# A recommendation head on one core: softmax chain at the seam of two halves, join of the last expert, unread products

## The chip, the cores and the metric

The kernel runs on one core of one Trainium2 chip. The metric is the time of one execution on the device in microseconds (us); the median of three runs of the kernel before is 606.93 us.

## The reference

512 samples with 64 rows of 768 numbers each are pooled by a masked softmax, and the pooled features go through a gate and eight experts:

```python
mask = x.sum(-1) != 0
scores = jnp.where(mask, jnp.einsum('bld,d->bl', x, aw), -jnp.inf)
p = jax.nn.softmax(scores, axis=-1)
feature = jnp.einsum('bl,bld->bd', p, x)                     # [512, 768]
g_h = relu(einsum('bd,hdk->bhk', feature, gW1) + gb1)        # 4 heads, 384 wide
gate = softmax(einsum('bhk,hke->bhe', g_h, gW2) + gb2)[b, D] # 8 experts
h1 = relu((einsum('bd,edk->ebk', feature, eW1) + eb1) * inv1 + bn1_b)
h2 = relu((einsum('ebk,eko->ebo', h1, eW2) + eb2) * inv2 + bn2_b)
rep = einsum('be,ebo->bo', gate, h2)
out = softmax((einsum('bo,hoc->bhc', rep, hW) + hb)[b, D])   # [512, 2]
```

x is 100 MB, the weights are 66 MB, all of it float32.

## The kernel before

**Halves, rounds, tiles.** The samples are cut into two halves (`NCH` = 2 chunks of 256). x is read in 32 rounds of eight tiles; a tile is 128 rows by 768. The first 16 rounds (`FIRST_ROUNDS`) belong to the first half. A ring in SBUF holds four rounds. SyncE (SP) issues four loads a round, two tiles each, at most four of them in flight, and waits for ring space through `feat_added` (`load_round`, L327).

**What happens to a round.** VectorE multiplies each tile with `aw` and sums it (`score_tiles`, L617). ScalarE sums the rows for the mask (`sum_rows`, L421). Once all eight tiles are done: VectorE masks (`mask_scores`, L623 and L627), TensorE turns the scores (`turn_scores`, L892), VectorE takes the maximum (`softmax_max`, L632), ScalarE the exponential (`softmax_exp`, L428), VectorE normalises (`softmax_norm`, L638 and L640), TensorE turns the probabilities (`turn_probs`, L896), ScalarE places them in a window (`place_probs`, L439), and TensorE adds p times x into `feat_ps` (`add_features`, L914, 32 instructions a round). Every engine works in the order of its program. The steps of round r stand between the tiles of round r + 1, at places that are written out by hand in each engine's loop. Round 16 belongs to the second half, but its eight tiles stand in the first loop, so that round 15's steps have tiles to stand between.

**From the features to the experts.** After 16 rounds ScalarE and VectorE copy `feat_ps` (`copy_rows`, L444 and L646), TensorE turns it (`turn_features`, L927), ScalarE writes the high parts and VectorE the remainders (`features_hi`, L449; `features_lo`, L652). Matrices are multiplied as three products of high and low parts (L852 to L854). A weight piece (a *unit*, 384 rows by 384 columns) is loaded by GpSimd into a ring of four (L386), its high part made by ScalarE (`split_hi`, L406) and its low part by VectorE (`split_lo`, L605). There are 112 units, one in each *slot* of a second loop: gate weights, then eight experts, first for one half, then for the other. The three first experts of the first half use a plain float32 product for their second layer (L883). A slot is a third of an x round: each slot takes up to three tiles of the second half, and the steps of the round before stand at fixed thirds. `SLOT_THIRD` says with which third slot 0 begins: before with the first third of round 17. GpSimd's first two pieces wait for the first load of round 15, the next two for its last load (L370 to L373). `set_params` (L756 to L777) unpacks biases, scales and small weights out of PSUM, and stands behind the features on VectorE.

**The joining of experts.** A gate column is spread over the partitions by a product (`gate_broadcast`, L938, after the unit in the slot behind `pick_gate`). `add_expert` multiplies the three tiles of an expert's output by it (L693) and adds them to `rep` (L697). After the last expert of a half `head_logits` (L960) multiplies with the heads' weights, `head_pick` (L702 to L710) picks a sample's head, `head_exp` (L525) and `head_norm` (L714, L715) make the softmax, and SP stores the result (L358).

The loop of VectorE up to the seam, and what follows it:

```python
for r in range(FIRST_ROUNDS + 1):
    max_at, norm_at = (2, 3) if r == FIRST_ROUNDS else (3, 5)
    score_tiles(r, range(0, 1))
    if r:
        mask_scores(r - 1)
    score_tiles(r, range(1, max_at))
    if r:
        softmax_max(r - 1)
...
split_lo(0)
split_lo(1)
copy_rows(1)
for g in range(2):
    features_lo(1, g)
set_params()
```

Of the kernel before, what the change touches and what calls it, by code (L numbers as in the profile page):

```python
# [9 lines left out]
ALU = mybir.AluOpType  # L10
# [3 lines left out]
P = 128  # L14
# [14 lines left out]
WIN = 30  # L29
LOW = 32  # L30
# [6 lines left out]
def rec_kernel(nc, x, D, aw, gW1, gb1, gW2, gb2, eW1, eb1, bn1_g, bn1_b, eW2, eb2, bn2_g, bn2_b, hW, hb, out):  # L37
# [16 lines left out]
    with ExitStack() as ctx:  # L54
# [92 lines left out]
        SLOT_THIRD = THIRDS * (FIRST_ROUNDS + 1)  # L147
# [80 lines left out]
        logit_ps = turn_ps[:, CHUNK:2 * CHUNK]  # L228
        gate_bc = turn_ps[:, 0:CHUNK]
# [57 lines left out]
        rep_added = sem("rep_added")  # L287

# [38 lines left out]
        def _(sp):  # L327
            def load_round(r):
                if r >= RING_ROUNDS:

                    sp.wait_ge(feat_added, r + 1 - RING_ROUNDS)
# [30 lines left out]
        def _(pool):  # L362
# [5 lines left out]
            for u in range(SLOTS):  # L368
                c, kind, q, half = UNITS[u]
                if u in (0, 2):  # L370

                    r = FIRST_ROUNDS - 1
                    pool.wait_ge(x_loaded[r % RING_ROUNDS][0 if u == 0 else CG - 1], x_count(r))  # L373
# [22 lines left out]
        def _(act):  # L396
# [132 lines left out]

            for r in range(FIRST_ROUNDS + 1):  # L530

                exp_at, place_at = (2, 4) if r == FIRST_ROUNDS else (4, 7)
                sum_rows(r, range(0, exp_at))
                if r:
                    softmax_exp(r - 1)
                sum_rows(r, range(exp_at, 5 if place_at > 5 else place_at))
                if r == BLOCK_ROUNDS + 1:
                    copy_rows(0)
                sum_rows(r, range(5, place_at))
                if r:  # L540
                    place_probs(r - 1)
                sum_rows(r, range(place_at, ROUND_TILES))
                if r == BLOCK_ROUNDS + 1:
                    for g in range(2):
                        features_hi(0, g)
            split_hi(0)
            split_hi(1)
            copy_rows(1)
# [3 lines left out]
            for s in range(SLOTS):  # L552
# [20 lines left out]
                if third == 1 and r <= ROUNDS:  # L573
# [9 lines left out]
        def _(dve):  # L583
# [468 lines left out]
```

## Time and profile before

| what | value |
|---|---|
| median of three runs | 606.93 us (606.55 to 607.15) |
| the profiled execution's own time | 607.16 us |
| its span, first to last instruction | 605.4 us |
| TensorE (PE) busy | 516.6 us, 85% |
| VectorE (DVE) busy | 483.5 us, 80% |
| ScalarE (ACT) busy | 454.7 us, 75% |
| chain that ended last | PE 53%, DMA 24%, DVE 13%, issue 5%, ACT 5% |
| moved from HBM | 167.32 MB, 276 GB/s over the span |

Shares of the whole span mix stages that have different limits: the loads, VectorE and TensorE take turns. So the stages are read one by one. Matmuls overlap, and their ends are modelled: busy time on PE is an upper bound. The product spacing is seen from starts, not from durations. The time of the runs is 1.8 us longer than the span of the profiled execution; a change of the span is taken as a change of the time.

### The profile page before, as it was taken

How to read it: one execution, taken by the hardware profiler on the slowest of the kernel's cores; microseconds unless marked ns; L12 is line 12 of the kernel's file. 1: busy time of each engine (PE TensorE's matmuls, PEld its weight loads, DVE VectorE, ACT ScalarE, POOL GpSimd, SP SyncE). 2: the span in 40 equal slices, each digit the busy share in tenths (PEclk: the TensorE clock that was granted, in tenths of full speed). 3: DMA queues.
4: the chain of work that ended last, by engine and by line, in shares of the span. 5: the costliest groups of instructions: out<-in, count | busy, mean ns of one | idle time of the engine just before them, and what ended most of it. 6: DMA issues, size and time to landing. Idle time of an engine off the chain costs nothing.

```text
span 605.4 us, 11281 instructions
## 1 busy us (share of the span) xinstructions
PE 516.6 (85%) x4191; PEld 415.8 (69%) x4191; DVE 483.5 (80%) x961; ACT 454.7 (75%) x1007; POOL 81.1 (13%) x118
## 2 busy tenths in 40 slices
PE   0376564875699999999999989999999999999994
PEld 0111121211688888778878778889999999999994
DVE  6989999996899989879999997565376666657663
ACT  5989999997699899879998985455545665665651
POOL 0000000000110220201111111111211222222200
PEclk9967888767699999999999999999999999999998
DMA  8999999999999999999999744455555665666510
GB/s 315 401 363 401 401 401 401 379 405 404 402 388 375 355 387 386 348 370 326 329 370 356 272 132 125 153 168 163 180 158 156 178 183 190 170 188 191 167 69 0
DMA packets 52338, 168.05 MB, mean 278 GB/s; under 512 B 4796, under 2 KB 5040, under 8 KB 52284
## 3 DMA queue, kind: packets, MB, share of 16 engines
q1 hardware_dynamic: 36012, 100.88, 43.9%
q0 software_dynamic: 16128, 66.07, 33.6%
q8 instruction: 33, 0.54, 0.4%
q10 hardware_dynamic: 144, 0.39, 0.2%
q14 instruction: 21, 0.17, 0.1%
HBM read 167.32 MB, written 0.00 MB: 276 GB/s over the span
## 4 chain that ended last, share of the span: by engine, by line
PE 53%; DMA 24%; DVE 13%; issue 5%; ACT 5%; SPq 0%; ACTq 0%; DVEq 0%
DMA xring<-in_r_x_dram 24%; PE z_ps L852 14%; PE z_ps L853 14%; PE z_ps L854 14%; DVE prod_out L617 6%; DVE wlo L605 4%; PE feat_ps L914 4%; PE z_ps L883 4%; ACT copy_out L421 2%; ACT whi L406 2%; DVE h_hi L673 1%; DVE h L693 1%; PE turn_ps L947 0%; PE turn_ps L960 0%; DVE h_lo L675 0%
## 5 line engine op out<-in xcount | busy, mean ns | idle before, releaser
L617 DVE CUSTOM_DVE_ANT_0 prod_out<-xring,aw_bc 128x768 bf16<-128x768 f32 x256 | 233.3, 947 | 11.0 <-DMA xring<-in_r_x_dram 10.4
L421 ACT ACTIVATE copy_out<-xring 128x768 bf16<-128x768 f32 x256 | 212.7, 832 | 13.5 <-DMA xring<-in_r_x_dram 12.6
L852 PE MATMUL z_ps<-feat_hi,whi 128*128 128x256 f32 x720 | 207.4, 288 | 1.5 <-DVE feat_lo L652 1.2
L605 DVE TENSOR_TENSOR wlo<-wraw,whi 128x1152 fp32r<-128x1152 f32 x106 | 143.4, 1354 | 77.4 <-ACT whi L406 76.1
L853 PE MATMUL z_ps<-feat_lo,whi 128*128 128x256 f32 x720 | 204.7, 284 | 0.0
L854 PE MATMUL z_ps<-feat_hi,wlo 128*128 128x256 f32 x720 | 204.6, 284 | 0.0
L406 ACT ACTIVATE whi<-wraw 128x1152 fp32r<-128x1152 f32 x106 | 122.7, 1158 | 61.3 <-PE z_ps L854 61.3
L852 PEld LDWEIGHTS z_ps<-feat_hi,whi 128*128 128x128 f32 x720 | 139.1, 193 | 3.2 <-DVE feat_lo L652 1.6
L853 PEld LDWEIGHTS z_ps<-feat_lo,whi 128*128 128x128 f32 x720 | 139.2, 193 | 0.0
L854 PEld LDWEIGHTS z_ps<-feat_hi,wlo 128*128 128x128 f32 x720 | 139.0, 193 | 0.0
L914 PE MATMUL feat_ps<-xring,pwin 128*32 128x384 f32 x1024 | 116.8, 595 | 20.4 <-ACT pwin L439 20.3
L457 ACT ACTIVATE h<-z_ps,bias,scale 128x256 f32<-128x256 f32 x144 | 78.8, 560 | 38.0 <-PE z_ps L854 37.0
L386 POOL DMA_DIRECT2D wraw<-in_L_rec_eW_dram x90 | 67.3, 748 | 258.1 <-DVE wlo L605 251.4
L914 PEld LDWEIGHTS feat_ps<-xring,pwin 128*32 128x32 f32 x1024 | 31.7, 123 | 70.4 <-issue 44.7
L852 PE MATMUL z_ps<-h_hi,whi 128*128 128x256 f32 x234 | 66.8, 285 | 2.3 <-DVE h_lo L675 1.4
L853 PE MATMUL z_ps<-h_lo,whi 128*128 128x256 f32 x234 | 66.2, 283 | 0.0
L854 PE MATMUL z_ps<-h_hi,wlo 128*128 128x256 f32 x234 | 66.2, 283 | 0.0
L421 ACT ACTIVATION_READ_ACCUMULATOR copy_out<-xring 128x1 f32 x256 | 48.0, 188 | 0.0
L852 PEld LDWEIGHTS z_ps<-h_hi,whi 128*128 128x128 f32 x234 | 44.9, 192 | 2.9 <-issue 1.6
L853 PEld LDWEIGHTS z_ps<-h_lo,whi 128*128 128x128 f32 x234 | 44.9, 192 | 0.0
L854 PEld LDWEIGHTS z_ps<-h_hi,wlo 128*128 128x128 f32 x234 | 44.9, 192 | 0.0
L892 PEld LDWEIGHTS soft_ps<-ident,masked 128*8 128x8 f32 x32 | 2.7, 83 | 47.5 <-issue 25.9
(97 smaller groups left out, 331.6 us busy)
## 6 DMA issues: line engine op xcount, KB each, us to landing
xring<-in_r_x_dram SPq DMA_DIRECT2D x128, 768.0 KB, 8.1
wraw<-in_L_rec_eW_dram POOLq DMA_DIRECT2D x90, 576.0 KB, 4.5
wraw<-in_L_rec_gW_dram POOLq DMA_DIRECT2D x16, 576.0 KB, 5.8
w2raw<-in_L_rec_eW_dram POOLq DMA_DIRECT2D x6, 576.0 KB, 5.6
aw_bc<-in_L_rec_aw_dram ACTq DMA_DIRECT2D x1, 384.0 KB, 5.6
w2raw<-in_L_rec_gW_dram SPq DMA_DIRECT2D x1, 48.0 KB
h<-in_L_rec_eb_dram SPq DMA_DIRECT2D x1, 24.0 KB
h<-in_L_rec_bn_g_dram SPq DMA_DIRECT2D x1, 24.0 KB
```

The lines of the kernel that those rows point to most:

```text
L386: pool.dma_start(wraw[:, raw_slot(u), :, :], src).then_inc(w_loaded[raw_slot(u)], 16)
L406: nc.scalar.activation(whi[:, split_slot(u), :, :], wraw[:, raw_slot(u), :, :], ACT.Copy).then_inc(hi_ready, 1)
L421: nc.scalar.activation(copy_out[:, t % 2, :], xring[:, r % RING_ROUNDS, j, i, :], ACT.Copy, accum_out=rowsum[:, r % 2, t:t + 1]).then_inc( ...
L457: ins = nc.scalar.activation(dest, src, ACT.Relu, bias=bias[:, col:col + 1], scale=scale[:, col:col + 1])
L605: nc.vector.tensor_tensor(wlo[:, split_slot(u), :, :], wraw[:, raw_slot(u), :, :], whi[:, split_slot(u), :, :].bitcast(F32), ALU.subtract) ...
L617: nc.vector.tensor_tensor_reduce(out=prod_out[:, t % 2, :], in0=xring[:, r % RING_ROUNDS, j, i, :], in1=aw_bc[:, :], scale=1.0, scalar=0.0 ...
L673: nc.vector.tensor_copy(h1_hi[:, ks, :], h1[:, ks, :]).then_inc(h1_hi_ready, 1)
L852: nc.tensor.matmul(psum_tile, w_hi, a_hi, start=first, stop=False)
L853: nc.tensor.matmul(psum_tile, w_hi, a_lo, start=False, stop=False)
L854: return nc.tensor.matmul(psum_tile, w_lo, a_hi, start=False, stop=last)
L883: last = nc.tensor.matmul(z, w2raw[:, half, k, cols], h1[:, kk, :], start=(kk == 0), stop=(kk == KT - 1))
L914: last = nc.tensor.matmul(feat_ps[32 * j:32 * j + 32, half, 0:DM // 2], pwin[:, 2 * j + i, at:at + 32], xring[:, r % RING_ROUNDS, j, i, DM ...
```

## The change

It has four parts. (1) The first loops run over 16 rounds instead of 17. Round 15's mask, maximum, exponential, normalisation and placement come directly behind its own tiles; `set_params` stands between mask and maximum, the weight splits of units 0 and 1 between the later steps, and then three tiles of round 16 (its first third) ahead of `copy_rows`. The other five tiles of round 16 go into slots 0 and 1, and all later rounds stand two slots later. (2) GpSimd's first two pieces wait for the third load of round 15, and SP holds round 16's loads until these two pieces have landed. (3) From round 12 (`BUSY_FROM`) to 15, TensorE makes products of the identity with itself that nobody reads: three after turning the probabilities, and nine (two in round 15) after adding the features. (4) The last expert is multiplied and added tile by tile, `head_logits` takes each tile as it comes and writes to two other PSUM banks, and `head_pick` treats both groups of samples in one operation where it can.

```diff
+BUSY_FROM = 12
...
-        SLOT_THIRD = THIRDS * (FIRST_ROUNDS + 1)
+        SLOT_THIRD = THIRDS * FIRST_ROUNDS + 1
...
+        out_ps = [soft_ps[:, 0:2 * H], feat_ps[:, 0, 0:2 * H]]
...
             def load_round(r):
+                if r == FIRST_ROUNDS:
+                    for u in range(AHEAD):
+                        sp.wait_ge(w_loaded[u], 16)
...
-                    pool.wait_ge(x_loaded[r % RING_ROUNDS][0 if u == 0 else CG - 1], x_count(r))
+                    pool.wait_ge(x_loaded[r % RING_ROUNDS][CG - 2 if u == 0 else CG - 1], x_count(r))
...
-            for r in range(FIRST_ROUNDS + 1):
-                exp_at, place_at = (2, 4) if r == FIRST_ROUNDS else (4, 7)
-                sum_rows(r, range(0, exp_at))
+            for r in range(FIRST_ROUNDS):
+                sum_rows(r, range(0, 4))
                 if r:
                     softmax_exp(r - 1)
...
+            softmax_exp(FIRST_ROUNDS - 1)
             split_hi(0)
+            place_probs(FIRST_ROUNDS - 1)
             split_hi(1)
+            sum_rows(FIRST_ROUNDS, to_score(0))
             copy_rows(1)
...
-                if third == 1 and r <= ROUNDS:
+                if third == 1 and FIRST_ROUNDS < r <= ROUNDS:
                     softmax_exp(r - 1)
...
+            def add_last():
+                c, q = NCH - 1, E - 1
+                dve.wait_ge(gate_bc_ready, E * NCH)
+                for m in range(HT):
+                    dve.wait_ge(z_read, tiles(panel_of(c, "c", q), m))
+                    nc.vector.tensor_tensor(h2[:, m, :], h2[:, m, :], gate_bc, ALU.mult).then_inc(last_gated, 1)
+                    dve.wait_ge(last_gated, m + 1)
+                    if m == 0:
+                        dve.wait_ge(rep_added, E * NCH - 1)
+                    nc.vector.tensor_tensor(rep[:, m, :], rep[:, m, :], h2[:, m, :], ALU.add).then_inc(last_added, 1)
...
                 for b in range(CB):
-                    link(nc.vector.tensor_tensor(osel[:, b, :, :],
-                                                 logit_ps[:, 8 * b:8 * b + 2 * H].rearrange("p (h c) -> p h c", c=2),
-                                                 hb_bc[:, :, :], ALU.add))
-                    link(nc.vector.tensor_tensor(osel[:, b, :, :], osel[:, b, :, :],
-                                                 head_is[:, CB * c + b, :].unsqueeze(2).to_broadcast([P, H, 2]),
-                                                 ALU.mult))
-                    link(nc.vector.tensor_reduce(ol[:, b, :], osel[:, b, :, :].rearrange("p h c -> p c h"),
-                                                 AX.X, ALU.add))
+                    last = nc.vector.tensor_tensor(osel[:, b, :, :], out_ps[b].rearrange("p (h c) -> p h c", c=2),
+                                                   hb_bc[:, :, :], ALU.add)
+                link(last)
+                link(nc.vector.tensor_tensor(osel[:, :, :, :], osel[:, :, :, :],
+                                             head_is[:, CB * c:CB * c + CB, :].unsqueeze(3).to_broadcast([P, CB, H, 2]),
+                                             ALU.mult))
+                link(nc.vector.tensor_reduce(ol[:, :, :], osel[:, :, :, :].rearrange("p b h c -> p b c h"), AX.X, ALU.add))
                 nc.vector.tensor_reduce(omax[:, :], ol[:, :, :], AX.X, ALU.max, negate=True).then_inc(omax_ready, 1)
...
-            for r in range(FIRST_ROUNDS + 1):
+            for r in range(FIRST_ROUNDS):
...
+            mask_scores(FIRST_ROUNDS - 1)
+            set_params()
+            softmax_max(FIRST_ROUNDS - 1)
+            softmax_norm(FIRST_ROUNDS - 1)
             split_lo(0)
             split_lo(1)
+            score_tiles(FIRST_ROUNDS, to_score(0))
             copy_rows(1)
             for g in range(2):
                 features_lo(1, g)
-            set_params()
...
-            add_expert(NCH - 1, E - 1)
+            add_last()
...
-                for b in range(CB):
-                    for m in range(HT):
-                        last = nc.tensor.matmul(logit_ps[:, 8 * b:8 * b + 2 * H], rep[:, m, P * b:P * b + P],
-                                                hW_m[:, m, :, :], start=(m == 0),
-                                                stop=(m == HT - 1))
+                pe.wait_ge(feat_ready, 2 * NBLK)
+                if c == 0:
+                    pe.wait_ge(rep_added, E)
+                for m in range(HT):
+                    if c:
+                        pe.wait_ge(last_added, m + 1)
+                    for b in range(CB):
+                        last = nc.tensor.matmul(out_ps[b], rep[:, m, P * b:P * b + P], hW_m[:, m, :, :],
+                                                start=(m == 0), stop=(m == HT - 1))
...
+            def keep_busy(n):
+                for _ in range(n):
+                    nc.tensor.matmul(z_ps[:, ZB - 1, 0:P], ident[:, :], ident[:, :], start=True, stop=True)
...
             for r in range(FIRST_ROUNDS):
                 turn_probs(r)
+                if r >= BUSY_FROM:
+                    keep_busy(3)
...
                 add_features(r, r + 1 if r + 1 < FIRST_ROUNDS else None)
...
+                if r >= BUSY_FROM:
+                    keep_busy(9 if r + 1 < FIRST_ROUNDS else 2)
```

## Rows read from the trace of the kernel before

**Rows 1.** Page, DMA issues: issuer, count, KB each, median us from issue to landing.

```profile
xring<-in_r_x_dram SPq DMA_DIRECT2D x128, 768.0 KB, 8.1
wraw<-in_L_rec_gW_dram POOLq DMA_DIRECT2D x16, 576.0 KB, 5.8
```

**Rows 2.** Timeline of VectorE at the seam: start, duration, instruction, count [idle before].

```profile
137.49 0.95 DVE L617 CUSTOM_DVE_ANT_0 prod_out<-xring,aw_bc 128x768 bf16<-128x768 f32 x1
...
140.11 0.96 DVE L617 CUSTOM_DVE_ANT_0 prod_out<-xring,aw_bc 128x768 bf16<-128x768 f32 x1 [1.66 <-DMA xring<-in_r_x_dram]
...
140.99 0.17 DVE L623 TENSOR_SCALAR penalty<-rowsum 128x8 f32<-128x8 f32 x1
...
142.16 0.27 DVE L632 TENSOR_REDUCE neg_max<-soft_ps 8x2 f32<-8x128 f32 x1
...
151.50 2.63 DVE L605 TENSOR_TENSOR wlo<-wraw,whi 128x1152 fp32r<-128x1152 f32 x2 [1.00 <-ACT whi L406]
154.04 0.55 DVE L646 COPY rows<-feat_ps 128x384 f32<-128x384 f32 x1
156.20 1.20 DVE L652 TENSOR_TENSOR feat_lo<-z_ps,feat_hi 128x384 fp32r<-128x384 f32 x2 [1.61 <-ACT feat_hi L449]
157.32 0.25 DVE L758 COPY gW_sb<-turn_ps 128x96 f32<-128x96 f32 x1
...
159.19 0.17 DVE L776 COPY bias<-h 128x12 f32<-128x12 f32 x1
```

**Rows 3.** Timeline of TensorE at the seam.

```profile
129.23 2.79 PE L914 MATMUL feat_ps<-xring,pwin 128*32 128x384 f32 x16 [0.98 <-ACT pwin L439]
...
145.37 2.79 PE L914 MATMUL feat_ps<-xring,pwin 128*32 128x384 f32 x32 [0.46 <-ACT pwin L439]
154.74 1.54 PE L927 MATMUL z_ps<-ident,rows 128*128 128x128 f32 x6 [6.58 <-DVE rows L646]
157.46 0.58 PE L852 MATMUL z_ps<-feat_hi,whi 128*128 128x256 f32 x1 [1.17 <-DVE feat_lo L652]
```

**Rows 4.** Windows: stretch, length, busy us of each engine, granted clock, DMA share, GB/s.

```profile
148.10:154.70 6.60, 0.06 (x4) 0.00 (x0) 5.37 (x9) 4.70 (x9) 0.81 (x2) 0.81 1.03 400
157.40:162.40 5.00, 4.94 (x23) 4.95 (x24) 4.86 (x22) 2.94 (x7) 0.32 (x1) 0.50 1.03 406
...
186.00:280.00 94.00, 93.91 (x771) 76.06 (x770) 81.45 (x182) 83.16 (x204) 15.38 (x21) 1.00 0.99 367
280.00:360.00 80.00, 75.51 (x671) 62.47 (x669) 79.31 (x157) 74.47 (x173) 12.78 (x18) 1.00 0.83 297
```

**Rows 5.** Timeline of all engines in the tail.

```profile
595.17 0.28 PE L938 MATMUL turn_ps<-gateT,pick 128*128 128x256 f32 x1
595.38 0.56 ACT L457 ACTIVATE h<-z_ps,bias,scale 128x256 f32<-128x256 f32 x1 [0.51 <-PE z_ps L854]
596.07 0.95 DVE L693 TENSOR_TENSOR h<-h,turn_ps 128x768 f32<-128x768 f32 x1 [4.34 <-ACT h L457]
597.06 0.96 DVE L697 TENSOR_TENSOR rep<-rep,h 128x768 f32<-128x768 f32 x1
598.07 1.55 PE L960 MATMUL turn_ps<-hW_sb,rep 128*128 128x8 f32 x12 [2.62 <-DVE rep L697]
599.66 0.17 DVE L702 TENSOR_TENSOR osel<-turn_ps,hb_bc 128x8 f32<-128x8 f32 x1 [1.64 <-PE turn_ps L960]
...
601.04 0.30 ACT L525 ACTIVATE oexp<-ol,omax 128x2 f32<-128x2 f32 x1 [5.11 <-DVE omax L710]
```

**Rows 6.** Timeline of ScalarE at the seam.

```profile
150.32 2.20 ACT L406 ACTIVATE whi<-wraw 128x1152 fp32r<-128x1152 f32 x2
```

**Rows 7.** Timeline of GpSimd: the issues of the first four weight pieces.

```profile
129.42 1.23 POOL L386 DMA_DIRECT2D wraw<-in_L_rec_gW_dram x2 [127.96 <-DMA xring<-in_r_x_dram]
136.87 1.05 POOL L386 DMA_DIRECT2D wraw<-in_L_rec_gW_dram x2 [6.21 <-DMA xring<-in_r_x_dram]
```

**Rows 8.** Waits of SP's DMA queue from 240 to 265 us: us in total, times, longest.

```profile
SPq L337 <- PE feat_ps L914: 13.5, 2, 8.1
SPq L335 <- DMA xring<-in_r_x_dram: 3.4, 1, 3.4
```

More of the change, by code:

```diff
@@ L287, in rec_kernel @@
         rep_added = sem("rep_added")
+        last_gated = sem("last_gated")
+        last_added = sem("last_added")
         out_logits = sem("out_logits")
@@ L527, in head_exp @@
                 last.then_inc(oexp_ready, 1)
-            for r in range(FIRST_ROUNDS + 1):
-                exp_at, place_at = (2, 4) if r == FIRST_ROUNDS else (4, 7)
-                sum_rows(r, range(0, exp_at))
+            for r in range(FIRST_ROUNDS):
+                sum_rows(r, range(0, 4))
                 if r:
                     softmax_exp(r - 1)
-                sum_rows(r, range(exp_at, 5 if place_at > 5 else place_at))
+                sum_rows(r, range(4, 5))
                 if r == BLOCK_ROUNDS + 1:
                     copy_rows(0)
-                sum_rows(r, range(5, place_at))
+                sum_rows(r, range(5, 7))
                 if r:
                     place_probs(r - 1)
-                sum_rows(r, range(place_at, ROUND_TILES))
+                sum_rows(r, range(7, ROUND_TILES))
                 if r == BLOCK_ROUNDS + 1:
@@ L779, in _ @@
             dve.wait_ge(aw_loaded, 16)
-            for r in range(FIRST_ROUNDS + 1):
-                max_at, norm_at = (2, 3) if r == FIRST_ROUNDS else (3, 5)
+            for r in range(FIRST_ROUNDS):
                 score_tiles(r, range(0, 1))
@@ L785, in _ @@
                     mask_scores(r - 1)
-                score_tiles(r, range(1, max_at))
+                score_tiles(r, range(1, 3))
                 if r:
@@ L791, in _ @@
                         features_lo(0, g)
-                score_tiles(r, range(max_at, norm_at))
+                score_tiles(r, range(3, 5))
                 if r:
@@ L796, in _ @@
                     copy_rows(0)
-                score_tiles(r, range(norm_at, ROUND_TILES))
+                score_tiles(r, range(5, ROUND_TILES))
                 if r == BLOCK_ROUNDS + 2:
@@ L819, in _ @@
                     mask_scores(r - 1)
-                if third == 1 and r <= ROUNDS:
+                if third == 1 and FIRST_ROUNDS < r <= ROUNDS:
                     softmax_max(r - 1)
-                if third == 2 and r <= ROUNDS:
+                if third == 2 and FIRST_ROUNDS < r <= ROUNDS:
                     softmax_norm(r - 1)
@@ L952, in head_logits @@
             def head_logits(c):
-                pe.wait_ge(rep_added, E * (c + 1))
-                pe.wait_ge(gateT_ready, NCH)
-                if c:
-                    pe.wait_ge(gated_ready, E * NCH)
-                for b in range(CB):
-                    for m in range(HT):
-                        last = nc.tensor.matmul(logit_ps[:, 8 * b:8 * b + 2 * H], rep[:, m, P * b:P * b + P],
-                                                hW_m[:, m, :, :], start=(m == 0),
-                                                stop=(m == HT - 1))
+                pe.wait_ge(feat_ready, 2 * NBLK)
[7 more added lines that the diff above has]
+                                                start=(m == 0), stop=(m == HT - 1))
                 last.then_inc(out_logits, 1)
@@ L1020, in _ @@
                     turn_scores(r - 1)
-                if third == 2 and r <= ROUNDS:
+                if third == 2 and FIRST_ROUNDS < r <= ROUNDS:
                     turn_probs(r - 1)
```

## The prediction

> **What bounds the kernel now.** I read the page's list of transfers first, then the stages as windows, then the seam between the halves engine by engine, then the tail. Up to about 137 us the x loads set the pace: four in flight, 8.1 us each, so a round of four loads takes about 8.1 us [rows 1]. The seam follows. VectorE starts the last tile of round 15 at 137.49, and the first expert product starts at 157.46 [rows 2, 3]: 20 us in which TensorE does little. The reader should see why. Round 15's softmax runs between the tiles of round 16, the first of which comes only after 1.66 us of waiting for a load, at 140.11; its feature products start at 145.37 and are over by 148.2, yet the copy that needs them is at 154.04, behind the rest of round 16 and two weight splits [rows 2, 3]. From 148.10 to 154.70 TensorE has 0.06 us of work; the next windows find it at half clock, 0.50 from 157.40 to 162.40 [rows 4]. From 186 to 280 TensorE is busy 93.91 of 94 us, from 280 to 360 VectorE 79.31 of 80 [rows 4]; after that TensorE again. The tail is a chain from 595.38 to the end [rows 5].
>
> **The seam, step by step.** All times are on the trace of before.
>
> A tile costs VectorE 0.88 (140.11 to 140.99) [rows 2], so the last tile of round 15 ends at 138.4, and the mask, two operations of 0.17, at 138.75. set_params now stands here and no longer after the features: 157.32 to 159.3, 1.95 us [rows 2], with nothing beside it on VectorE that could hide it. The max starts at 140.7. In before, max to first feature product took 142.16 to 145.37, 3.21, with one tile in between [rows 2, 3]: without it 2.33. ScalarE now issues a weight split of 1.10 (2.20 for two) [rows 6] between exp and placement; it runs beside the normalisation and the turn, and I add 0.15 for its end: products at 143.2, over at 145.9 by the 2.79 of 145.37 [rows 3].
>
> These products are not what ends last. ScalarE has the second split after the placement (143.15 to 144.25); VectorE subtracts (1.32, half of 2.63) [rows 2] to 145.6, scores three tiles of round 16 to 148.2 and only then copies. From that copy to the first expert product it was 3.42 (154.04 to 157.46), with six turns of 1.54 at half clock in it [rows 2, 3]; at full clock the turns halve, and part of that lies beside ScalarE's reads, so 3.0 to 3.4; I take 3.1, as the clock should still be up there. Start: **151.3 instead of 157.46, 6.2 us earlier.** Lower bound: 151.1. Upper bound, if a product queue or a load is late: 155.
>
> *What has to be in time.* The last four x loads of the half no longer share with round 16's. GpSimd waits for the third load of round 15, not its first, so the first two weight pieces go out some 4 us after 129.42 [rows 7]. A gW1 piece lands 5.8 us after issue [rows 1]: by 139.5, before ScalarE's split at 141.6. SP holds round 16, and everything behind it in its queue (all later x loads), until these two landed: about 139. Two round-16 loads, beside the other two pieces, need at most 8.1: by 147.1, and the third tile, which needs the second load, is due at 147.3. So this gate is hidden by a hair; if it is late, it costs what it is late, 0 to 2. Later x loads are behind by about the same, but at 240 to 265 SP waits 13.5 us for ring space and only 3.4 for loads [rows 8]: the ring is full, and the lag vanishes.
>
> *The unread products.* Price: 16 instructions of 384 columns take 2.79 at half clock, four side by side [rows 3], so 0.70 for 384 columns, 0.23 for 128; two instructions a product: 0.47 at half clock, 0.23 at full. Twelve a round are 2.8 at full clock, on top of 2.79 of features and 0.5 of turns: 6.1 of the round's 8.1, hidden. At half clock it would be 11.7, not hidden (a rival). What they buy: the 5.0 us at 0.50 after 157.40 do 2.5 us of work, so up to 2.5 [rows 4]. But the copy at 148.2 leaves TensorE without work from 146.4 (two products after the features) to 148.9 and again before the first unit. In before 6.6 idle us cost the clock. I take 0.5 back, bounds 0 and 2.5.
>
> *Two slots less lead.* Five tiles of round 16 move into the slots, and rounds 16 to 31 stand two slots later against the experts. TensorE's own work in the slots stays the same. The VectorE-bound stage lost at most 4.5 us against TensorE in 80 (75.51 busy) [rows 4]; by the code it is 19 slots long and becomes 21: 0.5, bounds 0 and 1.0. The first five slots now carry 13 tiles and five splits, 18 us of VectorE, but no feature products to give TensorE other work: I put 0.5 there, bounds 0 and 2.
>
> **The tail.** The broadcast of the last gate is the last product, at 595.17 [rows 5], and add_last waits for it before any tile. So its first two tiles do not run under the products; they start at about 595.5, not at 596.07. 768 columns cost 0.95 and 1152 cost 1.32 [rows 2, 5], hence about 0.46 for 256 against 0.32 for a plain third; six of them with hand-overs of 0.04 end at 598.2, where the old pair ended at 598.05. The Trainium skill ("VectorE: DVE Perf Modes", the section on the TRN2 errata) says that VectorE operations from SBUF pay a fixed extra time per instruction, so many small pieces cost more than one; by that the splitting gives up some 0.8 us, by a plain third nothing. The rows agree: 0.46, not 0.32. What is gained: of the head's 1.55 us [rows 5] only the last third, 0.5, comes after the last sum: 1.0. head_pick goes from seven operations (599.66 to 601.04, 0.2 each) [rows 5] to five, one pair without a hand-over: 0.5. Minus 0.1 for the later sum: **1.4**, bounds 0.8 and 2.3 (if the pieces cost a plain third).
>
> **Sum.** -6.2 (start) -0.5 (clock) +0.5 +0.5 (slots) -1.4 (tail) = -7.1. The profiled execution took 607.16, 0.23 over the median of 606.93; so 599.8 against the median.
>
> **Rivals.**
> 1. *The clock stays up through the seam.* For it: TensorE has work in nearly all of the time up to 146. Against: two idle stretches behind. It gives 2.0 more: 597.8. The Trainium skill ("TensorE: Matmul & The Clock Gate", Part 1) says that the half clock is the default and that activity releases it; by that the products should lift it. The trace agrees in direction: 0.50 after the idle stretch, full later.
> 2. *The seam is shorter, but by half.* Round 16's second load comes late, since SP sent it late, or nine products at half clock stand in front of the last turn (4.2 instead of 2.1); the start is near 154.5: -3.0, no clock, +1.0 for the slots, -1.4 for the tail: -3.4, 603.5. For it: the margin of 0.2 us above.
> 3. *Slower: the products hold TensorE's queue.* In rounds 12 to 15 the clock stays at half, a round needs 11.7 us against 8.1, and the last turn is 3 x 3.6 = 11 us late, so the start is at 162.3, 4.8 after before's; with +1.0 for the slots and -1.4 for the tail 611.3. It decides where the products and features of a round exceed 8.1 us at the granted clock. Against: the 32 feature products at 145.37 already run at full clock, twice as fast as those at 129.23 [rows 3], and after fewer products than now.
> 4. *Nothing arrives but the tail*: VectorE's stage from 280 swallows the earlier start, 605.5. Against: from 186 to 280 VectorE is busy 81.45 of 94 us [rows 4], so it can come to that stage earlier.
>
> **Chances.** Forecast 0.60, rival 1 0.17, rival 2 0.14, rival 3 0.03, rival 4 0.04, something between no change and this 0.02. The range 596.8 to 603.2 holds the first two with the bounds of their terms and about half of rival 2. A measurement of this kernel tells 0.2%, 1.2 us, from no change. Rival 4 stands on that edge, so half of it counts as the same. Faster 0.93, same 0.04, slower 0.03.
>
> **What would show it.** Right: the max of round 15 near 140.7 behind set_params; the copy of rows on VectorE near 148 right after three tiles; the first expert product near 151; the stages from 186 and from 280 with the same busy shares; six small operations on VectorE from about 595.5 before a shifted end, and four head instructions behind the last of them. Wrong: a first expert product after 154; VectorE waiting for a load before the third tile of round 16; turns of probabilities waiting behind unread products; unit 0 at full clock (then rival 1), or feature products of rounds 13 to 15 at half clock (then rival 3); or a stage from 280 that is longer than before by what the seam gave.

## The result, and the profile after

The changed kernel takes 601.12 us (median of four runs, 600.27 to 602.94) against 607.04 for the kernel before on the same chip: a ratio of 0.9906, 95% interval 0.9879 to 0.9933, 5.9 us less. Run again with the experiments it gave 602.39 against 607.45, 0.9920 (0.9906 to 0.9934), 5.1 us less. The forecast was 599.8, 7.1 less than the median of 606.93 that it started from; both medians lie in its range of 596.8 to 603.2, and the gain that it promised was too large by 1 to 2 us. A few single executions in these runs took far longer than the rest (1732 us in experiment 6, 1270 in experiment 9, where it is the profiled one, and 628 of the kernel before), and the ratios leave them out, so that a ratio need not be the quotient of the two medians beside it.

First the seam on VectorE, after (timeline; start, duration, instruction, idle before it). The tile is L627, the weight remainder L615, the copy L656.

```profile
137.16 0.94 DVE L627 CUSTOM_DVE_ANT_0 prod_out<-xring,aw_bc 128x768 bf16<-128x768 f32 x1
...
138.22 0.17 DVE L637 SCALAR_TENSOR_TENSOR masked<-penalty,score 128x8 f32<-128x8 f32 x1
138.31 0.25 DVE L779 COPY gW_sb<-turn_ps 128x96 f32<-128x96 f32 x1
...
140.19 0.17 DVE L797 COPY bias<-h 128x12 f32<-128x12 f32 x1
140.26 0.27 DVE L642 TENSOR_REDUCE neg_max<-soft_ps 8x2 f32<-8x128 f32 x1
...
142.34 1.36 DVE L615 TENSOR_TENSOR wlo<-wraw,whi 128x1152 fp32r<-128x1152 f32 x1 [0.59 <-ACT whi L415]
144.10 1.36 DVE L615 TENSOR_TENSOR wlo<-wraw,whi 128x1152 fp32r<-128x1152 f32 x1 [0.40 <-ACT whi L415]
145.38 0.95 DVE L627 CUSTOM_DVE_ANT_0 prod_out<-xring,aw_bc 128x768 bf16<-128x768 f32 x1
...
147.13 0.95 DVE L627 CUSTOM_DVE_ANT_0 prod_out<-xring,aw_bc 128x768 bf16<-128x768 f32 x1
...
148.01 0.55 DVE L656 COPY rows<-feat_ps 128x384 f32<-128x384 f32 x1
```

The same stretch on TensorE, after (L938 features, L1017 unread products, L951 turns, L876 the first expert product):

```profile
142.19 0.27 PE L920 MATMUL soft_ps<-ident,prob 128*128 128x128 f32 x1
142.30 0.83 PE L1017 MATMUL z_ps<-ident 128*128 128x128 f32 x6
143.06 2.79 PE L938 MATMUL feat_ps<-xring,pwin 128*32 128x384 f32 x32
145.78 0.71 PE L1017 MATMUL z_ps<-ident 128*128 128x128 f32 x4
148.71 1.54 PE L951 MATMUL z_ps<-ident,rows 128*128 128x128 f32 x6 [2.22 <-DVE rows L656]
151.42 0.58 PE L876 MATMUL z_ps<-feat_hi,whi 128*128 128x256 f32 x1 [1.17 <-DVE feat_lo L662]
```

Beside [rows 2, 3] the reader sees the order that the diff wrote down: mask, set_params, max, two remainders, three tiles, copy. The features are done at 145.8, and behind two unread products TensorE waits 2.22 us for the copy, as the tiles stand ahead of it. The first expert product comes at 151.42 instead of 157.46.

The clock, after (windows; columns as in rows 4):

```profile
124.90:146.40 21.50, 19.87 (x190) 12.04 (x181) 19.49 (x61) 17.51 (x50) 3.35 (x6) 1.00 0.91 346
146.40:148.70 2.30, 0.09 (x1) 0.02 (x1) 2.16 (x5) 1.48 (x4) 0.00 (x0) 1.00 1.05 420
151.40:155.60 4.20, 4.18 (x19) 4.18 (x20) 4.20 (x8) 2.90 (x7) 0.53 (x1) 0.50 1.02 402
155.60:186.00 30.40, 29.25 (x253) 27.11 (x252) 27.69 (x58) 29.08 (x66) 3.57 (x5) 1.00 1.03 396
...
349.95:352.25 2.30, 0.24 (x3) 0.08 (x2) 2.27 (x9) 2.30 (x6) 0.18 (x1) 1.00 0.56 128
353.60:357.00 3.40, 3.40 (x18) 3.40 (x17) 3.33 (x9) 3.36 (x9) 0.76 (x1) 0.50 0.53 146
```

It is at 2.4 GHz through the features of rounds 13 to 15 and stays there in the idle stretch; the half clock (1.2 GHz) comes right behind it, on the six turns, which take 1.54 us as before, and on the first unit. The last two lines are new: from 349.95 TensorE waits, at full clock, and at 353.6, when it has been at work again for 1.4 us, it falls to half for 3.4 us, in the middle of the experts. Before had nothing of the kind: 1.00 from 162.5 until the tail.

Where the difference grows and shrinks I take from the starts of the units. Each has nine products of the first kind (L852 before, L876 after; 18 of L883 or L907 in the plain ones), so every ninth start is a unit's first. At slots that are multiples of three both kernels have done the same number of rounds of features inside the slots, so the starts can be compared.

| first product of slot | before | after | difference |
|---|---|---|---|
| 0 | 157.5 | 151.4 | -6.0 |
| 1 | 163.0 | 156.6 | -6.4 |
| 6 | 182.9 | 177.2 | -5.7 |
| 27 | 279.3 | 273.5 | -5.8 |
| 42 | 348.8 | 343.4 | -5.4 |
| 45 | 363.8 | 359.9 | -3.9 |
| 111 | 591.9 | 588.2 | -3.7 |
| first exponential of the tail | 601.0 | 595.8 | -5.3 |
| end of the span | 605.4 | 600.5 | -4.9 |

(Slot 1 has the same place in both, since the first rounds of features follow later.) The profiled execution itself took 602.94, 2.5 over its span where before had 1.8: 0.7 of the missing gain lies outside the span, and this execution is the slowest of the four.

The tail, after (L715 and L719 multiply and add a tile, L985 head products, L724 the first picking operation, L534 the exponential):

```profile
591.30 0.28 PE L878 MATMUL z_ps<-h_hi,wlo 128*128 128x256 f32 x1
591.41 0.28 PE L962 MATMUL turn_ps<-gateT,pick 128*128 128x256 f32 x1
...
591.73 0.42 DVE L715 TENSOR_TENSOR h<-h,turn_ps 128x256 f32<-128x256 f32 x1 [3.76 <-PE turn_ps L962]
592.19 0.43 DVE L719 TENSOR_TENSOR rep<-rep,h 128x256 f32<-128x256 f32 x1
...
593.77 0.42 DVE L719 TENSOR_TENSOR rep<-rep,h 128x256 f32<-128x256 f32 x1
594.25 0.39 PE L985 MATMUL soft_ps<-hW_sb,rep 128*128 128x8 f32 x2 [0.18 <-DVE rep L719]
...
594.90 0.17 DVE L724 TENSOR_TENSOR osel<-soft_ps,hb_bc 128x8 f32<-128x8 f32 x1 [0.70 <-PE feat_ps L985]
...
595.78 0.29 ACT L534 ACTIVATE oexp<-ol,omax 128x2 f32<-128x2 f32 x1 [3.60 <-DVE omax L731]
```

VectorE's idle time ahead of the first piece is put down to the gate's product, 3.76, not to a tile. From the last product of the expert (595.05 before, 591.30 after) to the first exponential it is 4.48 us instead of 5.99.

### The profile page after: what moved, and what is told of

Read it like the earlier page. It is cut to its first block, busy times and chain, and to the rows that moved or that the text cites. A ratio compares the mean times of both kernels' runs of the same rounds, so it can differ in the third digit from the quotient of the medians.

```text
span 600.5 us, 11447 instructions
## 1 busy us (share of the span) xinstructions
PE 520.0 (87%) x4273; PEld 426.3 (71%) x4273; DVE 482.8 (80%) x961; ACT 455.3 (76%) x1007; POOL 81.3 (14%) x118
## 4 chain that ended last, share of the span: by engine, by line
PE 52%; DVE 23%; DMA 11%; issue 8%; ACT 4%; SPq 1%; ACTq 0%; DVEq 0%
DVE prod_out L627 15%; PE z_ps L876 14%; PE z_ps L877 14%; PE z_ps L878 14%; DMA xring<-in_r_x_dram 11%; PE feat_ps L938 4%; PE z_ps L907 4%; DVE wlo L615 3%; ACT copy_out L430 2%; ACT whi L415 1%; DVE h_hi L683 1%; DVE score L627 0%; SPq L356 0%; DVE h L703 0%; PE z_ps L1017 0%
## 5 line engine op out<-in xcount | busy, mean ns | idle before, releaser
L627 DVE CUSTOM_DVE_ANT_0 prod_out<-xring,aw_bc 128x768 bf16<-128x768 f32 x256 | 233.2, 947 | 6.9 <-DMA xring<-in_r_x_dram 6.3
L876 PE MATMUL z_ps<-feat_hi,whi 128*128 128x256 f32 x720 | 207.5, 288 | 2.5 <-DVE feat_lo L662 1.2
L878 PE MATMUL z_ps<-feat_hi,wlo 128*128 128x256 f32 x720 | 204.4, 284 | 0.0
L615 DVE TENSOR_TENSOR wlo<-wraw,whi 128x1152 fp32r<-128x1152 f32 x106 | 143.4, 1353 | 75.2 <-ACT whi L415 73.8
L876 PEld LDWEIGHTS z_ps<-feat_hi,whi 128*128 128x128 f32 x720 | 139.2, 193 | 4.0 <-DVE feat_lo L662 1.6
L878 PEld LDWEIGHTS z_ps<-feat_hi,wlo 128*128 128x128 f32 x720 | 138.8, 193 | 0.0
L938 PE MATMUL feat_ps<-xring,pwin 128*32 128x384 f32 x1024 | 109.7, 565 | 16.6 <-ACT pwin L448 16.5
L938 PEld LDWEIGHTS feat_ps<-xring,pwin 128*32 128x32 f32 x1024 | 31.1, 120 | 62.8 <-issue 40.3
L876 PE MATMUL z_ps<-h_hi,whi 128*128 128x256 f32 x234 | 67.6, 289 | 1.4 <-DVE h_lo L685 1.4
L878 PE MATMUL z_ps<-h_hi,wlo 128*128 128x256 f32 x234 | 66.9, 286 | 0.0
L876 PEld LDWEIGHTS z_ps<-h_hi,whi 128*128 128x128 f32 x234 | 45.5, 195 | 2.2 <-issue 2.2
L878 PEld LDWEIGHTS z_ps<-h_hi,wlo 128*128 128x128 f32 x234 | 45.6, 195 | 0.0
```

The lines of the kernel that those rows point to most:

```text
L615: nc.vector.tensor_tensor(wlo[:, split_slot(u), :, :], wraw[:, raw_slot(u), :, :], whi[:, split_slot(u), :, :].bitcast(F32), ALU.subtract) ...
L627: nc.vector.tensor_tensor_reduce(out=prod_out[:, t % 2, :], in0=xring[:, r % RING_ROUNDS, j, i, :], in1=aw_bc[:, :], scale=1.0, scalar=0.0 ...
L876: nc.tensor.matmul(psum_tile, w_hi, a_hi, start=first, stop=False)
L878: return nc.tensor.matmul(psum_tile, w_lo, a_hi, start=False, stop=last)
L938: last = nc.tensor.matmul(feat_ps[32 * j:32 * j + 32, half, 0:DM // 2], pwin[:, 2 * j + i, at:at + 32], xring[:, r % RING_ROUNDS, j, i, DM ...
```

## The experiments

All of them were run against the kernel before on the same chip, in five rounds. "Changed" is the changed kernel.

**1. Without the unread products.**

```diff
-BUSY_FROM = 12
+BUSY_FROM = 99
```

> The seam theory: the earlier start comes from the order of the steps, and the unread products are worth at most 1 us. Without them the feature products of rounds 14 and 15 fall to half clock in part; the last 32 of them then end up to 2.7 us later (145.8 to 148.5), which the copy on VectorE at 148.0 hides to all but 0.5. First expert product at 151.4 to 152.2, ratio to before 0.990 to 0.993, profiled span 600 to 602. The rival (the products carry the gain, by keeping the clock up to the first units): without them the first expert product comes after 153.5, or the gain against before falls to 3 us or less, ratio 0.995 or more.

601.76 against 607.50, ratio 0.9907 (0.9894 to 0.9921): the same as with them. Timeline of TensorE in this kernel:

```profile
137.35 2.79 PE L938 MATMUL feat_ps<-xring,pwin 128*32 128x384 f32 x16 [0.97 <-ACT pwin L448]
...
143.13 2.79 PE L938 MATMUL feat_ps<-xring,pwin 128*32 128x384 f32 x32 [0.48 <-ACT pwin L448]
148.99 1.04 PE L951 MATMUL z_ps<-ident,rows 128*128 128x128 f32 x6 [3.07 <-ACT rows L453]
151.27 0.58 PE L876 MATMUL z_ps<-feat_hi,whi 128*128 128x256 f32 x1 [1.23 <-DVE feat_lo L662]
```

The first half of round 14's features does run at half clock (16 in 2.79), but the last 32 are at full clock anyway, and the first expert product comes at 151.27. The first unit takes 5.9 us, 0.7 more than in the changed kernel. The turns, on the other hand, were at full clock here (1.04 us instead of 1.54), and counted from the second mask operation of round 15 (138.74 here, 138.22 there) the first expert product comes after 12.5 us instead of 13.2. In the time nothing of either can be told. The gain does not come from the unread products.

**2. The tail alone, on the kernel before.** The edits are those of part 4 of the change.

```diff
-            add_expert(NCH - 1, E - 1)
+            add_last()
...
-                pe.wait_ge(rep_added, E * (c + 1))
...
+                    if c:
+                        pe.wait_ge(last_added, m + 1)
```

> Only the join of the last expert and the head's picking, on the kernel before; seam as before. Sum of parts: 1.2 us less (last product to first exponential 5.9 in before, 4.4 after, of which 0.25 is a shifted last product), ratio 0.998. Rival (the split costs VectorE what the head gains, since add_last waits for the last gate): 0.3 us or less, ratio 0.9995 or more. First expert product unchanged at 157.4 to 157.6.

605.47 against 607.50, ratio 0.9971 (0.9961 to 0.9982), 1.8 us by the ratio. Last expert product (594.80) to first exponential (599.29): 4.49 us; first unit at 157.3, as before. The tail is worth 1.5 in the trace, and it stands by itself. The rest of the gain, 5.1 or 5.9 less these 1.8, belongs to the seam, that is to parts 1 and 2 of the change together; no run has the new order without the new waits of the loads (part 2), so their shares stay open.

**3. A bridge of products over the idle stretches of the seam.**

```diff
-                    keep_busy(9 if r + 1 < FIRST_ROUNDS else 2)
+                    keep_busy(9 if r + 1 < FIRST_ROUNDS else 11)
             turn_features(1)
+            keep_busy(5)
```

> Eleven instead of two products after the last features and five before the first unit, so that TensorE has no idle stretch over 0.6 us in the seam. If the idle stretches at 146.5 to 148.7 and 150.2 to 151.4 cost the clock, the first unit takes 3.3 us instead of 5.2 and the turns 0.8 instead of 1.5: first expert product at 150.7 to 151.4, second unit 2.0 to 2.8 us earlier than in the changed kernel, time 598.5 to 599.5 if nothing downstream takes it back. If ScalarE and VectorE bound the first five slots (the stall of 1.4 us in the fifth slot), the gain at the sixth slot is 1 us or less, time 600 to 601. If the clock does not depend on this (rival), the first unit still takes 5 us.

599.66 against 607.50, ratio 0.9873 (0.9860 to 0.9886). Windows of this kernel:

```profile
146.40:151.40 5.00, 4.64 (x38) 4.29 (x37) 3.65 (x10) 4.01 (x10) 0.25 (x1) 1.00 1.03 412
151.40:154.80 3.40, 3.38 (x28) 3.38 (x29) 3.40 (x6) 2.85 (x7) 0.53 (x1) 1.00 1.03 407
```

The first unit starts at 151.4 as before the bridge, takes 3.4 us at full clock, and the next starts at 154.8 instead of 156.6. The 1.8 us arrive: slot 6 is 1.8 earlier too (175.4), and slot 111 1.9 (586.3). So the first slots had room, and two products after the last features were too few. The run fills both idle stretches at once, so it doesn't tell which of the two cost the clock.

**4. The copy ahead of the tiles.**

```diff
             split_hi(1)
-            sum_rows(FIRST_ROUNDS, to_score(0))
+            sum_rows(FIRST_ROUNDS, to_score(0)[:1])
             copy_rows(1)
             for g in range(2):
                 features_hi(1, g)
+            sum_rows(FIRST_ROUNDS, to_score(0)[1:])
...
             split_lo(1)
-            score_tiles(FIRST_ROUNDS, to_score(0))
             copy_rows(1)
+            score_tiles(FIRST_ROUNDS, to_score(0)[:1])
             for g in range(2):
                 features_lo(1, g)
+            score_tiles(FIRST_ROUNDS, to_score(0)[1:])
```

> The copy of the features stands behind one tile of round 16 on ScalarE and ahead of all on VectorE; the other tiles come later, nothing else is changed. If the tile work ahead of the copy ends last (my step), the copy on VectorE moves from 148.0 to 145.8 to 146.0, and the first expert product from 151.4 to 149.0 to 149.5. What of the 2 us reaches the end is open: 1 to 2 us less than the changed kernel if the first slots have slack, 0 if VectorE and ScalarE bound them (then the fifth slot's stall grows from 1.4 to 3). Rival (the feature products or a load end last): the copy stays after 147.5.

599.76 against 607.50, ratio 0.9873 (0.9859 to 0.9886). The copy on VectorE, and the first expert product (now L878):

```profile
146.37 0.56 DVE L657 COPY rows<-feat_ps 128x384 f32<-128x384 f32 x1 [0.46 <-PE feat_ps L940]
```

```profile
149.36 0.39 PE L878 MATMUL z_ps<-feat_hi,whi 128*128 128x256 f32 x1 [1.23 <-DVE feat_lo L663]
```

What ended last was the tile work and not the features: now the copy waits for the features (0.46), and the first unit comes 2 us earlier, or 2.5 counted from the second mask operation (138.68 here). The edit also takes the wait for round 16's loads from in front of the copy; that no load held VectorE up there is seen in the changed kernel itself, whose three tiles follow each other without a wait. TensorE's idle stretches are shorter here, and in this execution the first unit ran at full clock (149.4 to 152.7), so part of the gain is the clock.

**5. The last gate ahead of the last unit.**

```diff
+                if s == SLOTS - 1:
+                    gate_broadcast(*PICK_SLOT[s - 1])
                 unit(s)
...
-                if s - 1 in PICK_SLOT:
+                if s - 1 in PICK_SLOT and s < SLOTS - 1:
                     gate_broadcast(*PICK_SLOT[s - 1])
```

> The last gate's broadcast stands ahead of the last unit on TensorE, not behind it. My step: the first two tiles of the last expert wait for that product alone. Then their four VectorE operations run under the last unit, only the third tile's two follow it, and from the last expert product to the first exponential it is 3.3 to 3.5 us instead of 4.5: 1.0 to 1.1 us less than the changed kernel. Rival (VectorE or the reading of the tiles is late anyway): 0.3 us or less.

601.40 against 607.66, ratio 0.9898 (0.9884 to 0.9911). Tail of this kernel, the last expert product, the third tile's multiplication and the exponential:

```profile
592.34 0.28 PE L878 MATMUL z_ps<-h_hi,wlo 128*128 128x256 f32 x1
...
593.25 0.42 DVE L715 TENSOR_TENSOR h<-h,turn_ps 128x256 f32<-128x256 f32 x1 [0.20 <-ACT h L466]
...
595.72 0.29 ACT L534 ACTIVATE oexp<-ol,omax 128x2 f32<-128x2 f32 x1 [2.50 <-DVE omax L731]
```

3.38 us instead of 4.48: 1.1 less, and the piece that ends last now waits for the tile (ACT h), not for the gate. In the trace the step is shown. The time (0.9898 beside 0.9906 and 0.9920) moves the same way but by less than the intervals can tell.

**6. The waits in the expert stage filled.**

```diff
+                if s in (31, 37, 43):
+                    tile = MT * (s // 2 + 1)
+                    pe.wait_ge(z_read, tile + 1 - ZB)
+                    for _ in range(5):
+                        nc.tensor.matmul(z_ps[:, tile % ZB, 0:P], ident[:, :], ident[:, :], start=True, stop=True)
                 if third == 2 and FIRST_ROUNDS < r <= ROUNDS:
                     turn_probs(r - 1)
```

> Five unread products (some 1.25 us) ahead of the turn of the probabilities in slots 31, 37 and 43, where TensorE waits 1.1 to 2.1 us for VectorE. If that wait, longer than the 1.3 us of before, is what costs the clock once in each profiled execution with the two-slot shift (1.5 us for the slot behind it), no stretch at half clock remains between 200 and 500 us, the stage of slots 26 to 46 takes 97.8 instead of 99.3, and the time falls by 1 to 1.5 us. If TensorE is the bound there after all, the products cost what they last: up to 3.8 us more. If the fall has nothing to do with the wait, it stays and nothing changes.

602.10 against 607.66, ratio 0.9900 (0.9884 to 0.9915); the profiled span is 598.8. The waits of TensorE between 260 and 375 us, in us in total, times and longest: first in the kernel before, then in the changed one, then in this one.

```profile
PE soft_ps L896 <- DVE prob L640: 4.5, 6, 1.3
```

```profile
PE soft_ps L920 <- DVE prob L650: 5.4, 4, 2.1
```

```profile
PE soft_ps L920 <- DVE prob L650: 2.3, 3, 1.0
```

And a window of this kernel around slots 36 to 45:

```profile
315.00:358.00 43.00, 41.02 (x366) 34.60 (x365) 42.62 (x84) 39.12 (x90) 6.46 (x9) 1.00 0.78 278
```

Behind the two-slot shift TensorE waits less often but longer for the probabilities, 2.1 instead of 1.3 us. With the products in those waits the clock stays at 1.00, and from the start of slot 27 to that of slot 48 it takes 98.2 us (273.1 to 371.3) instead of 99.3. The products cost nothing there. The median of the time shows none of it; the table behind experiment 10 gives a possible reason.

**7. set_params later.**

```diff
             mask_scores(FIRST_ROUNDS - 1)
-            set_params()
...
             copy_rows(1)
+            set_params()
...
-                    keep_busy(9 if r + 1 < FIRST_ROUNDS else 2)
+                    keep_busy(9 if r + 2 < FIRST_ROUNDS else 2)
```

> set_params stands between the copy of the features and their remainders on VectorE, where it waits 1.6 us anyway, and the products behind the features of round 14 are two instead of nine, so that the turn doesn't wait for them. If the 1.95 us of set_params are on the path as I put it, the first expert product comes 1.5 to 2 us earlier, at 149.4 to 149.9. If the loads of round 16 end last once the chain is shorter (they landed at 144.7 and 146.7), the copy comes at 147.6 instead of 148.0, and with 0.3 for the end of set_params the first expert product stays at 151.0 to 151.5.

602.41 against 607.66, ratio 0.9913 (0.9900 to 0.9927): no gain. ScalarE's first and third sum of round 16, and the first expert product:

```profile
145.44 0.84 ACT L430 ACTIVATE copy_out<-xring 128x768 bf16<-128x768 f32 x1 [2.23 <-DMA xring<-in_r_x_dram]
...
147.52 0.84 ACT L430 ACTIVATE copy_out<-xring 128x768 bf16<-128x768 f32 x1 [0.32 <-DMA xring<-in_r_x_dram]
```

```profile
151.89 0.58 PE L876 MATMUL z_ps<-feat_hi,whi 128*128 128x256 f32 x1 [1.75 <-DVE feat_lo L662]
```

In this execution all of the first half came some 0.7 us later (the second mask operation is at 138.94 instead of 138.22), so I count from there: 12.95 us to the first expert product instead of 13.20. The max comes 1.5 us sooner behind the mask (0.53 instead of 2.04), and the time goes into waiting for round 16's loads: 2.23 on ScalarE. The 1.95 us of set_params were on the path, but the load stands right behind them.

**8. Copy first, gate first and filled waits together.** The edits of 4, 5 and 6.

> The copy first (as in the fourth run), the last gate first and the filled wait together. If the three add up: first expert product at 149.4, no half clock in the stage of slots 26 to 46, 3.4 us from the last product to the exponential; span about 594.7, ratio to before 0.983 (0.981 to 0.985). If the filled wait costs instead, 0.986 or more.

598.70 against 607.66, ratio 0.9853 (0.9840 to 0.9867). From the last expert product (588.86) to the exponential (592.24) 3.38; no half clock in the stage; but 3.4 us of it in the first unit, which took 4.8, so the second unit stands 1.5 us worse against the first than in experiment 4. By their ratios 4, 5 and 6 are worth 2.4, 0.9 and 0.8 us against the changed kernel (mean of 0.9906 and 0.9920); 4.1 in all would be 0.9845, which lies in the measured interval; the shares of 5 and 6 taken alone are smaller than the intervals can tell.

**9. The joined kernel with a bridge.** Four products instead of two after the last features, five before the first unit.

```diff
-                    keep_busy(9 if r + 1 < FIRST_ROUNDS else 2)
+                    keep_busy(9 if r + 1 < FIRST_ROUNDS else 4)
             turn_features(1)
+            keep_busy(5)
```

> The three joined edits, with four instead of two products after the last features and five between the turn of the features and the first unit. The joined kernel had 3.4 us at half clock from 150.6 on, in its first unit, which took 4.8 us. If the two idle stretches ahead of it are what let the clock fall, the first unit takes 3.3 to 3.5 us, the second unit starts 1.3 to 1.5 us earlier against the first, and the time falls by about 1.3 us, ratio to before 0.982 to 0.984. If the products stand in the way of the turn or the first unit, the first expert product is up to 0.8 us later and nothing is gained.

598.57 against 607.45, ratio 0.9844 (0.9830 to 0.9858). The pair, with and without the bridge, was run again on one chip:

> The joined kernel with the bridge once more, since its profiled execution said nothing of the seam. As before: first unit 3.3 to 3.5 us if the idle stretches cost the clock; then 1.0 to 1.5 us less than the joined kernel beside it. If the products stand in the way, the first expert product is later by up to 0.8 us against the mask of round 15, and the two kernels are within 0.5 us.

> The joined kernel without the bridge, on the same chip as the run before it, for that comparison. Its first unit at half clock for 0 to 5 us, as the phase falls (4.8 us long in its first profile); no half clock in slots 26 to 46; ratio to before 0.984 to 0.987.

With the bridge 598.07, ratio 0.9845 (0.9831 to 0.9858); without it 598.00, ratio 0.9848 (0.9834 to 0.9861). In the profiles the bridge does what it should (first unit 149.1 to 152.4, no half clock from there to the tail), but without it the first unit was at full clock in this execution too (149.6 to 152.9). That execution paid elsewhere: half clock from 165.9 on, behind a wait of 1.88 us in slot 4, and slot 6 at 175.8 instead of 173.8; with the bridge the same wait, 1.87 us, was followed by no fall. In the median I can tell no difference. The joined kernel is faster than both the kernel before and the changed one (0.9848 beside 0.9906 and 0.9920, intervals apart).

**10. The changed kernel again.**

> The changed kernel once more, for a second profiled execution. If the fall to half clock in the stage of slots 26 to 46 comes with the two-slot shift and the wait of 2.1 us, it is there again, once, at slot 32, 38 or 44, and costs 1.5 us; if it was chance, it is not there and the profiled span is near 598.9. The seam: first expert product 13.3 to 13.5 us after the mask of round 15, first unit 5.1 to 5.9. The tail: 4.4 to 4.5 us from the last expert product to the first exponential.

602.39 against 607.45 (above). Half clock from 353.7 for 3.4 us, in slot 44, as in the first profile; slot 27 to slot 48 takes 99.3 again; the tail 4.48.

The profiled executions of this study, without that of experiment 9, for the expert stage:

| kernels | fall to half clock in the stage | start of slot 27 to start of slot 48, us |
|---|---|---|
| before, tail alone | none | 97.3 in both |
| changed (twice), bridge, copy first | one, in slot 44 | 99.3 in all four |
| no products, gate first, params late | one, in slot 38 | 98.2 in all three |
| filled wait, joined (twice), joined with bridge | none | 98.2 in all four |

Every execution with the shift and without the filling has one fall, and none of the others has one in these slots. Which wait it follows changes. TensorE's two long waits, first in the changed kernel, then in experiment 1, and the clock behind the first of them there:

```profile
323.86 0.33 PE L920 MATMUL soft_ps<-ident,prob 128*128 128x128 f32 x1 [2.07 <-DVE prob L650]
...
352.17 0.33 PE L920 MATMUL soft_ps<-ident,prob 128*128 128x128 f32 x1 [2.06 <-DVE prob L650]
```

```profile
324.50 0.42 PE L920 MATMUL soft_ps<-ident,prob 128*128 128x128 f32 x1 [2.07 <-DVE prob L650]
...
352.82 0.33 PE L920 MATMUL soft_ps<-ident,prob 128*128 128x128 f32 x1 [1.02 <-DVE prob L650]
```

```profile
324.60:328.00 3.40, 3.40 (x17) 3.40 (x18) 3.37 (x6) 3.37 (x9) 0.75 (x1) 0.50 1.04 395
```

The wait in slot 37 has the same length in all seven executions (2.06 to 2.08); in three of them the clock fell at its end, in four it did not, and then it fell behind the wait in slot 43. So a wait of this length costs the clock sometimes, and no run shows what decides it. Behind slot 37 the fall costs nothing at the end: slots 36 to 38 take 16.5 us instead of 15.0 (experiment 1), but VectorE goes on in the meantime, TensorE waits less for it afterwards, and slots 39 to 44 take 26.8 instead of 28.3. Behind slot 43 only 0.45 comes back: slot 44 takes 7.64 us instead of 6.14, slot 46 3.26 instead of 3.71, and 1.05 us stay. So filling the waits saves about 1 us in some executions and nothing in others, which fits a median that hardly moves; how often either kind occurs is not known.

## Why the prediction was nearly right, and where it was too large

The steps, as the sum had them, against the first profile of the changed kernel:

| term | forecast | measured |
|---|---|---|
| start of the first unit | -6.2 | -6.0 |
| clock in the first unit | -0.5 | -0.4 |
| first slots | +0.5 | +0.8 |
| VectorE-bound stage (slots 6 to 111) | +0.5 | +1.9, 1.05 of it the clock |
| tail | -1.4 | -1.5 to the exponential, -1.2 to the end |
| span | -7.1 | -4.9 |

**The seam** came in the order and nearly at the times that were worked out: max at 140.26 (140.7), products at 143.06 (143.2), copy at 148.01 (148.2), first unit at 151.42 (151.3). That the last of these fits to 0.1 is luck. The last tile of round 15 started 0.33 us earlier than on the trace of before (137.16 against 137.49), and from the copy to the first expert product it took 3.41 us, as long as before, where the sum had 3.1 because the clock "should still be up there": the six turns were at half clock. The two errors cancel. Experiment 4 shows that the tile work ahead of the copy was the last to end, as said. "Hidden by a hair" holds as well: SP issued round 16 at 138.41 (about 139), ScalarE waited 0.63 and 0.21 us for its two loads, VectorE's third tile not at all. Experiment 7 shows how little was left: 1.5 us less of chain gave 0.25.

**The unread products** cost nothing and brought nothing that can be told in the time (experiment 1). Rival 1 did not come: two products after the features leave 2.2 us idle. It was right about the price, though: with the bridge the clock stays up, and that is worth 1.8 (2.0 forecast). The Trainium skill ("TensorE: Matmul & The Clock Gate", Part 1) states that activity releases the half clock. The trace agrees: 1.00 from 124.9 to 148.7 under nearly unbroken work, where the same rounds without the products swing between 0.50 and 1.00. Rivals 2 and 3 did not come, nor did rival 4, since the seam's gain reached the tail but for the 1.9 us of the next paragraph.

**The term that was too small** is "two slots less lead": 0.5 with bounds 0 and 1.0 for the stage from 280. I took a mean rate from the windows, lost time per slot. Apart from the clock that nearly holds: 98.2 us from slot 27 to slot 48 instead of 97.3, 0.9, at the upper end of its bounds. What the mean hides is that the shift gathers TensorE's waits for the probabilities into fewer and longer ones, 2.1 instead of 1.3 us, and that such a wait can cost the clock afterwards, 1.05 us more when it is the last one. That is a mechanism that I had priced at the seam and not looked for here. That the fall hangs on these waits is shown by the table above: it came in seven executions of seven with them and in none of four in which they were filled. That it is the length of the wait is not shown: the same 2.07 us in slot 37 brought it in three executions and not in four.

**The tail** was right in sum (1.4 forecast) and nearly in its parts. A piece took 0.42 us (0.46 forecast; a plain third would be 0.32), and three pairs took 2.46 us (591.73 to 594.19) where one pair of three times the width took 1.95. The Trainium skill ("VectorE: DVE Perf Modes", the section on the TRN2 errata) states that a VectorE operation from SBUF pays a fixed extra time per instruction. These durations agree: three pieces of 0.42 are 1.26 against 0.95 for the whole. The forecast's own working has a slip here: six operations of 0.46 with hand-overs of 0.04 from 595.5 on end at 598.5 and not at 598.2; that the starts came 0.41 apart hides it. The forecast said that add_last waits for the gate before any tile; experiment 5 shows that moving that product ahead of the unit is worth another 1.1 in the trace.

## What to carry to other kernels

When a chain is shortened, ask at each step what ends next: here a tile in front of a copy, then a load, and each edit is worth only the distance to it. An order written by hand that is shifted against another keeps its mean load and still changes where the waits fall; read the longest wait on each engine after such a shift, not only the busy shares. Cheap work that nobody reads paid here only where it covered the idle stretch right before the expensive work; products further ahead of it bought nothing, and in the joined kernel even such a bridge brought nothing that the times can tell.

## What the runs showed of the hardware that was not expected

The fall of the clock does not come at a fixed distance from a wait. In the first profile TensorE went on at full speed for 1.4 us after the wait that ended at 352.17 and then had 3.4 us at 0.50 under full work (18 products in 3.4 us, 29 in 3.2 us ahead of the wait). In experiment 1 the half clock began 0.1 us after the end of an equal wait, and in the changed kernel an equal wait, the one that ended at 323.86, was followed by none. The slot that pays is the one behind the wait, and a profile's idle column alone shows neither whether one pays nor which.

The phase of the first half varies between executions: the second mask operation of round 15 was at 138.22, 138.72 and 138.94 in three profiles, with the same instructions ahead of it. Starts in two profiles should be compared from such a step on. Time outside the span varies too: 1.8 us in the profiled execution of before, 2.5 in that of the changed kernel and 2.8 in that of the fourth experiment.
